# Two spacer buffers in turn between gathers, and row sums laid evenly over the four 32-row parts

## The chip, the cores and the metric

The kernel runs on all 8 cores of one Trainium2 chip. The batch of 2048 rows is split into 8 parts of 256, and each core computes its part from its own copies of all tables and weights; the cores exchange nothing. The time is the device time of the slowest core in microseconds (us), and the time of a kernel is the median over its runs.

## The reference, cut to what matters

```python
# ids (2048, 40); tbl_f (rows_f, 64); param (64, 780, 64); W_top1 (796, 512); W_top2 (512, 256); W_top3 (256, 1)
e = stack([tbl_f[ids[:, f]] for f in range(40)], axis=1)     # 2048 x 40 x 64, f32
p, q = e[:, rowidx], e[:, colidx]                            # the 780 pairs i < j
z = einsum('bie,fie,bif->bi', p, param, q)                   # 2048 x 780
h = concatenate([z, dense_ctx], axis=1)                      # 796 wide
h = maximum(h @ W_top1 + b_top1, 0)
h = maximum(h @ W_top2 + b_top2, 0)
y = h @ W_top3
```

Each pair (i, j) has its own 64 x 64 matrix: a row of one embedding goes through it and is multiplied with the other embedding and summed. All is in float32.

## The kernel before, in words

The 40 fields are grouped into 20 **couples** F of two fields. Four of them (0, 1, 2 and 4) have small tables, which are loaded whole and looked up by matmuls with one-hot rows (lines 401 to 407). The other 16 are **gathered**: POOL issues four indirect DMAs for each (two blocks of 128 rows, two fields), so 64 in all, numbered here from 0. Couple 7 has the gathers 12 to 15, couple 9 the gathers 20 to 23, couple 10 the gathers 24 to 27. They land in a ring of seven stages. PE then **turns** a couple (line 415, two transposes), and ACT copies it from PSUM to `pT` and `p4` (lines 319 and 325).

The pairs are worked off in 105 **items** in a fixed order. For an item, PE multiplies weights with `pT` into a ring of three places of the PSUM tensor `T` (`bilinear`, line 435; four matmuls, or two for the items of kind single, each recorded as two passes since the values are float32), and DVE multiplies the result with `p4` into a ring of 12 places, `prod` (lines 372 and 377). The product then has to be summed over its rows: `reduce`, line 462, multiplies it with a constant selection matrix, so that the sums of one item land in four rows (two for a single) of `z`. Such a matmul writes 32 of the 128 rows of `z`, one of the four **parts**, and two of them (`h` 0 and 1) make an item (one makes a single). Items are summed in 13 **bursts** of 5 to 9 items, numbered here from 0; a burst is put into PE's queue three items behind its last item. Bursts 0 to 11 fill `z` three times over (a group of four bursts each), and ACT takes `z` away behind each group (`take_z`). The last burst writes another tensor (line 452). Then come the three layers.

SyncE (SP) loads the weights of the items in chunks of four, 0.5 MB each, into a ring of 32 places; the chunk of items 44 to 47 waits until PE is done with 16 items. Directly behind it in SP's queue stand all the loads for the layers (lines 271 to 273): seven of 0.26 MB, one of 0.5 MB, one small.

POOL does nothing but gather. From the fourth gather on, a small addition on a scratch tensor, the **spacer**, stands between two gathers:

```python
if done > SPACED_FROM:
    pool.tensor_tensor(spacer[:, :], spacer[:, :], spacer[:, :], ALU.add).then_inc(spacer_ready, 1)
    pool.wait_ge(spacer_ready, 1 + done - SPACED_FROM)
```

PE works strictly through its own queue. It turns couple 7 before item 9, couple 8 before item 13, couple 9 before item 17 and couple 10 before item 22; a turn waits for the couple's four gathers (`gathered`).

Of the kernel before, what the change touches and what calls it, by code (L numbers as in the profile page):

```python
# [9 lines left out]
ALU = mybir.AluOpType  # L10
# [3 lines left out]
P = 128  # L14
# [50 lines left out]
NI = len(ITEMS)  # L65


def plan_sums():


    places, taken, half_free, g = [], 0, None, 0
    for item in ITEMS:
        if g < 3 and item.kind == "single" and half_free:
            places.append((g, half_free[0], half_free[1] + 2))
            half_free = None
            continue
        if g < 3 and taken == GROUP_ITEMS:
            g, taken, half_free = g + 1, 0, None
        if g == 3:
            places.append((g, [(n % LAST_QUADRANTS, ROWS_PER_SLOT * (n // LAST_QUADRANTS)) for n in (2 * taken, 2 * taken + 1)]))  # L80
        else:
            places.append((g, taken % 4, ROWS_PER_SLOT * (taken // 4)))
            if item.kind == "single":
                half_free = places[-1][1:]
        taken += 1
    return places


PLACES = plan_sums()
FULL_GROUPS = 3  # L90
W1_BLOCKS = 2 * FULL_GROUPS + 1
FIRST_LAST = min(n for n in range(NI) if PLACES[n][0] == FULL_GROUPS)
FIRST_ITEM = [min(n for n in range(NI) if max(f // 2 for f in ITEMS[n].fields) >= F) for F in range(COUPLES)]
CHUNKS = [(0, 2), (2, 4)] + [(a, min(a + 4, NI)) for a in range(4, NI, 4)]
GROUP_ENDS = [max(n for n in range(NI) if PLACES[n][0] == g) + 1 for g in range(FULL_GROUPS)] + [NI]
# [14 lines left out]

def burst_of(n):
    return next(x for x, (a, b) in enumerate(BURSTS) if a <= n < b)


def build(B, CTX, table_rows, H1, H2):
# [26 lines left out]
    with ctx:  # L142
        def sb(name, shape, dt=F32):
            return ctx.enter_context(nc.sbuf_tensor(name, shape, dt))
# [32 lines left out]
        spacer = sb("spacer", [P, SPACER])  # L177
# [62 lines left out]
        closes = {burst_of(max(n for n in range(NI) if PLACES[n][0] == g)): g for g in range(FULL_GROUPS)}  # L240
# [37 lines left out]
        @block.gpsimd  # L278
        def _(pool):
            pool.memset(spacer[:, :], 0.0).then_inc(spacer_ready, 1)  # L280
            pool.wait_ge(spacer_ready, 1)
            pool.wait_ge(idx_loaded, 16)
            done = 0
            for n, F in enumerate(GATHERED_COUPLES):
                if n >= STAGES:
                    pool.wait_ge(turned, n - STAGES + 1)
                for c in range(BLOCKS):
                    for x in range(2):
                        f = 2 * F + x
                        pool.indirect_dma_start(  # L290
                            out=stage[:, n % STAGES, c, x, :], out_offset=None, in_=tables[f][:, :],
                            in_offset=bass.IndirectOffsetOnAxis(ap=idx[:, c, ORDER[f]:ORDER[f] + 1], axis=0),
                        ).then_inc(gathered[n % STAGES], 16)
                        done += 1
                        if done > SPACED_FROM:
                            pool.tensor_tensor(spacer[:, :], spacer[:, :], spacer[:, :], ALU.add).then_inc(spacer_ready, 1)  # L296
                            pool.wait_ge(spacer_ready, 1 + done - SPACED_FROM)

        @block.scalar
        def _(act):  # L300
# [27 lines left out]
            def take_z(g):  # L328
                act.wait_ge(reduced, 1 + burst_of(max(n for n in range(NI) if PLACES[n][0] == g)))
                act.copy(zs[:, g, :], z[:, :]).then_inc(z_taken, 1)  # L330
# [61 lines left out]
        def _(pe):  # L392
# [46 lines left out]
            def reduce(x):  # L439
# [4 lines left out]
                for n in range(a, b):  # L444
                    g, *place = PLACES[n]
                    values = prod[:, n % PROD_RING, :, :, :]
                    if g == FULL_GROUPS:
                        for t, (v, row) in enumerate(place[0]):
                            first = all(v != u for m in range(FIRST_LAST, n) for u, _ in PLACES[m][1]) and (
                                t == 0 or v != place[0][0][0])  # L450
                            for h in range(2):
                                mm = pe.matmul(z_last[32 * v:32 * v + 32, :], sel_quad(row), values[:, h, t, :],  # L452
                                               start=(first and h == 0), stop=(n == b - 1), skip_group_check=True)
                        continue
                    v, row = place
                    first = all(PLACES[m][:2] != (g, v) for m in range(n))
                    if first and n >= GROUP_ITEMS:
                        pe.wait_ge(z_taken, g)
                    last = all(PLACES[m][:2] != (g, v) for m in range(n + 1, NI))
                    single = ITEMS[n].kind == "single"  # L460
                    for h in range(1 if single else 2):
                        mm = pe.matmul(z[32 * v:32 * v + 32, :], sel_single(row) if single else sel_quad(row),  # L462
                                       values[:, h, :, :].rearrange("p t b -> p (t b)"), start=(first and h == 0),
                                       stop=(last and h == (0 if single else 1)))
# [131 lines left out]
```

## Time and profile before

| | us |
|---|---|
| median of 3 runs | 228.04 (228.01 to 228.37) |
| the profiled execution, its own time | 227.98 |
| its span in the slowest core (core 6) | 226.4 |
| spans of the 8 cores | 224.1 to 226.4 |
| PE busy (matmuls) | 203.2 |
| DVE busy | 132.8 |
| POOL busy | 95.7 |
| ACT busy | 45.0 |

Engines are PE (TensorE), DVE (VectorE), ACT (ScalarE), POOL (GpSimd) and SP (SyncE). Times inside the profile count from the first instruction of a core, and all rows are of core 6 if no other is named. The busy times are sums over the whole span. The chain of waits tells what the end depended on: it is followed back from the last instruction, at each step to what released it. The granted clock is a share of 2.4 GHz, which is one of two levels; the other is 1.2 GHz.

### The profile page before, as it was taken

What the parts mean: (1) busy time and instruction counts of PE and PEld (TensorE: products, weight loads), DVE (VectorE), ACT (ScalarE), POOL (GpSimd) and SP (SyncE); (2) the same over time, 40 slices, a digit from 0 to 9 for tenths busy, and PEclk for the clock granted to TensorE, in tenths of its full rate; (3) what the DMA queues carried; (4) which work ended last, traced back from release to release, by engine and by line L of the source; (5) the groups of instructions that cost most, each with busy time, mean ns of one, the idle gap of its engine ahead of it and who ended that gap; (6) DMA issues with size and microseconds to landing.
All of it is one profiled execution on the core that took longest, in us unless ns stands there. A gap on an engine that the chain in (4) does not pass through costs nothing.

```text
span 226.4 us, 4168 instructions; the slowest of 8 cores (224.1 to 226.4 us)
## 1 busy us (share of the span) xinstructions
PE 203.2 (90%) x1470; PEld 125.5 (55%) x1470; DVE 132.8 (59%) x139; ACT 45.0 (20%) x119; POOL 95.7 (42%) x130
## 2 busy tenths in 40 slices
PE   7799991996089999999999999999999999999996
PEld 5476460544063647547473755737474756638683
DVE  1894974329024867909596695929677795914000
ACT  3336280303030330313030303210030300000022
POOL 2777575757666666666575757520000000000000
PEclk9699999599758999999999999999999999999999
DMA  5999543014953241513343241503000000000000
GB/s 104 277 294 334 199 109 110 13 30 141 284 208 110 74 143 20 191 20 104 110 107 110 83 133 35 185 9 116 3 0 3 0 0 0 4 0 3 0 0 0
DMA packets 9102, 20.75 MB, mean 92 GB/s; under 512 B 2301, under 2 KB 2574, under 8 KB 9082
## 3 DMA queue, kind: packets, MB, share of 16 engines
q1 hardware_dynamic: 6570, 18.19, 24.3%
q0 software_dynamic: 2048, 2.10, 5.4%
q10 hardware_dynamic: 464, 0.19, 0.7%
q8 instruction: 12, 0.20, 0.3%
q14 instruction: 8, 0.07, 0.1%
HBM read 20.48 MB, written 0.00 MB: 90 GB/s over the span
## 4 chain that ended last, share of the span: by engine, by line
PE 61%; POOL 15%; issue 11%; DVE 6%; DMA 4%; DVEq 0%; ACT 0%; POOLq 0%; ACTq 0%
PE T L435 31%; PE z L462 20%; POOL stage L290 10%; DVE prod L377 6%; POOL spacer L296 5%; DMA stage<-tbl,idx 3%; PE turn L473 2%; PE T L473 2%; PE T L452 2%; PE turn L415 1%; PE T L512 1%; DMA idx<-ids 1%; PE T L518 0%; PE turn L476 0%; PE T L476 0%
## 5 line engine op out<-in xcount | busy, mean ns | idle before, releaser
L377 DVE TENSOR_TENSOR prod<-T,p 128x1024 f32<-128x1024 f32 x95 | 110.6, 1218 | 64.6 <-PE T L435 59.1
L435 PE MATMUL T<-pT,w 64*128 64x256 f32 x780 | 107.5, 405 | 3.1 <-DVE prod L377 2.7
L435 PEld LDWEIGHTS T<-pT,w 64*128 64x128 f32 x780 | 77.2, 193 | 31.1 <-issue 26.2
L290 POOL DMA_INDIRECT stage<-tbl,idx x64 | 62.7, 979 | 50.8 <-POOL spacer L296 46.9
L462 PE MATMUL z<-prod,consts_sb 128*32 128x512 f32 x380 | 49.7, 604 | 0.0
L296 POOL TENSOR_TENSOR spacer<-spacer 128x200 f32<-128x200 f32 x61 | 32.6, 534 | 1.3
L462 PEld LDWEIGHTS z<-prod,consts_sb 128*32 128x32 f32 x380 | 14.4, 111 | 29.1 <-issue 29.1
L319 ACT COPY pT<-turn 128x256 f32<-128x256 f32 x17 | 6.3, 372 | 119.2 <-PE turn L415 107.4
L325 ACT COPY p<-turn 32x256 f32<-32x256 f32 x68 | 24.7, 363 | 0.8
L415 PE MATMUL turn<-consts_sb,stage 128*128 128x128 f32 x28 | 6.6, 319 | 13.9 <-DMA stage<-tbl,idx 13.9
L360 DVE TENSOR_SCALAR onehot<-looked_ids_sb,row_of_sb 128x512 f32<-128x512 f32 x32 | 16.1, 575 | 3.0 <-ACT looked_ids_sb L311 3.0
L405 PE MATMUL turn<-onehot,looked_tables 125*64 125x256 f32 x96 | 13.5, 426 | 1.9 <-DVE onehot L360 1.9
L415 PEld LDWEIGHTS turn<-consts_sb,stage 128*128 128x128 f32 x28 | 3.0, 150 | 20.2 <-issue 20.2
L405 PEld LDWEIGHTS turn<-onehot,looked_tables 125*64 125x64 f32 x96 | 8.4, 151 | 6.7 <-issue 4.5
L330 ACT COPY zs<-z 128x512 f32<-128x512 f32 x3 | 1.8, 586 | 36.5 <-PE z L462 36.5
L372 DVE TENSOR_TENSOR prod<-T,pT 128x512 f32<-128x512 f32 x10 | 6.8, 683 | 2.9 <-PE T L435 2.9
L473 PE MATMUL turn<-zs,w_sb 128*128 128x256 f32 x24 | 5.9, 388 | 0.0
L473 PE MATMUL T<-zs,w_sb 128*128 128x256 f32 x24 | 5.7, 379 | 0.0
L435 PE MATMUL T<-q_last,w 64*128 64x256 f32 x20 | 5.0, 388 | 0.5 <-DVE prod L377 0.5
L473 PEld LDWEIGHTS turn<-zs,w_sb 128*128 128x128 f32 x24 | 4.4, 190 | 1.8 <-issue 1.2
L482 PE MATMUL turn<-prod 128*128 128x256 f32 x10 | 3.8, 556 | 1.6 <-DVE prod L379 1.6
L473 PEld LDWEIGHTS T<-zs,w_sb 128*128 128x128 f32 x24 | 4.6, 190 | 0.6
(37 smaller groups left out, 47.1 us busy)
## 6 DMA issues: line engine op xcount, KB each, us to landing
w<-param SPq DMA_DIRECT2D x25, 512.0 KB, 3.6
looked_tables<-tbl SPq DMA_DIRECT2D x8, 224.0 KB
w_sb<-w SPq DMA_DIRECT2D x7, 256.0 KB, 6.9
stage<-tbl,idx POOLq DMA_INDIRECT x64, 2.9
w<-param SPq DMA_DIRECT2D x2, 256.0 KB, 6.1
w_sb<-w SPq DMA_DIRECT2D x1, 512.0 KB, 8.3
looked_tables<-tbl SPq DMA_DIRECT2D x8, 26.0 KB
w<-param SPq DMA_DIRECT2D x1, 128.0 KB, 3.1
```

The source lines that it names most:

```text
L290: pool.indirect_dma_start(out=stage[:, n % STAGES, c, x, :], out_offset=None, in_=tables[f][:, :], in_offset=bass.IndirectOffsetOnAxis(ap= ...
L296: pool.tensor_tensor(spacer[:, :], spacer[:, :], spacer[:, :], ALU.add).then_inc(spacer_ready, 1)
L319: act.copy(pT[:, F, :], values).then_inc(p_ready, 1)
L325: copied = act.copy(p4[to:to + HALF, F // 2, h, :], values[E * x + HALF * h:E * x + HALF * (h + 1), :])
L360: dve.tensor_scalar(onehot[:, i % ONEHOTS, :], looked_ids[:, n, :], row_of[:, t:t + 1], None, ALU.is_equal).then_inc(onehot_made, 1)
L372: dve.tensor_tensor(to[:, :, 0, :], sums[:, :, 0, :], pT[:, k:k + 1, :].broadcast_to([P, 2, B]), ALU.mult).then_inc(prod_ready, 1)
L377: dve.tensor_tensor(to, sums, ps, ALU.mult).then_inc(prod_ready, 1)
L405: mm = pe.matmul(to[E * x:E * (x + 1), :], looked_tables[0:SLICE_ROWS, 2 * n + x, t, :], onehot[0:SLICE_ROWS, i % ONEHOTS, B * x:B * (x + 1)],
L415: mm = pe.transpose(to[:, P * c:P * (c + 1)], stage[:, n % STAGES, c, :, :].rearrange("p x e -> p (x e)"), ident)
L435: mm = pe.matmul(T[:, ring(n) + WIDE * t + B * h:ring(n) + WIDE * t + B * (h + 1)], w[rows, n % W_ITEMS, P * h:P * (h + 1)], values, start ...
L462: mm = pe.matmul(z[32 * v:32 * v + 32, :], sel_single(row) if single else sel_quad(row), values[:, h, :, :].rearrange("p t b -> p (t b)"), ...
L473: mm = pe.matmul(h1_sums[m], w1[:, k, P * m:P * (m + 1)], zs[:, k // 2, B * (k % 2):B * (k % 2 + 1)], start=(k == 0 and m % 2 == 0), stop= ...
```

## The change

Two things are changed.

**Spacers.** The scratch tensor gets two halves, used in turn. POOL no longer waits for the spacer that it has just issued. It waits ahead of a spacer for the one before the last, which was the last to use this half. A gather behind a spacer has no wait. Of POOL's queue, before:

```order
7 L290 DMA stage<-tbl,idx 128x64 x3
8 L296 TENSOR_TENSOR spacer<-spacer 128x200
9 L290 DMA stage<-tbl,idx 128x64 [waits spacer_ready]
10 L296 TENSOR_TENSOR spacer<-spacer 128x200
11 L290 DMA stage<-tbl,idx 128x64 [waits spacer_ready]
```

and now:

```order
7 L332 DMA stage<-tbl,idx 128x64 x3
8 L342 TENSOR_TENSOR spacer<-spacer 128x200
9 L332 DMA stage<-tbl,idx 128x64
10 L342 TENSOR_TENSOR spacer<-spacer 128x200
11 L332 DMA stage<-tbl,idx 128x64
12 L342 TENSOR_TENSOR spacer<-spacer 128x200 [waits spacer_ready]
13 L332 DMA stage<-tbl,idx 128x64
```

The wait moved from the gather to the spacer, and the pattern of rows 12 and 13 goes on to the last gather.

**Sums.** `plan_sums` lays the items of a burst over the four parts by how full each is in this burst, instead of item by item in turn over the group, and `plan_order` issues the matmuls of a burst one part after the other (0 1 2 3 0 1 2 3) where both matmuls of an item stood in a row before (0 0 1 1 2 2 3 3). Number and size of the matmuls and the bursts stay. The rows of W1 are laid out on the host to match. Matmuls for each part, and their order, in the bursts of 9 items or with an uneven share (all others have 4 4 4 2, 4 4 3 4 or 4 4 4 4 both before and after):

```
burst  matmuls  parts before  parts after  order before        order after
3      18       4 4 4 6       4 4 4 6      330011223300112233  012301230123012333
4      15       4 3 4 4       4 4 4 3      001223300112233     012301230123012
5      15       4 5 4 2       4 4 4 3      001122330011122     012301230123012
7      17       3 4 4 6       4 4 4 5      33001122330112233   01230123012301233
9      15       4 3 4 4       4 4 4 3      001122330012233     012301230123012
11     17       4 5 4 4       4 4 4 5      00112233001122331   01230123012301233
```

In PE's queue the bursts stand where they stood. The first burst of the second and third group waited for ACT's copy of `z` once for each part, and now does so once. Burst 4, before:

```order
186 L435 MATMUL T<-pT,w 128x256 x3
187 L462 MATMUL z<-prod,consts_sb 32x512 [waits prod_ready,z_taken]
188 L462 MATMUL z<-prod,consts_sb 32x512
189 L462 MATMUL z<-prod,consts_sb 32x512 [waits z_taken] x2
190 L462 MATMUL z<-prod,consts_sb 32x512
191 L462 MATMUL z<-prod,consts_sb 32x512 [waits z_taken]
192 L462 MATMUL z<-prod,consts_sb 32x512 x9
193 L435 MATMUL T<-pT,w 128x256 [waits prod_ready]
```

and now:

```order
186 L480 MATMUL T<-pT,w 128x256 x3
187 L500 MATMUL z<-prod,consts_sb 32x512 [waits prod_ready,z_taken]
188 L500 MATMUL z<-prod,consts_sb 32x512 x14
189 L480 MATMUL T<-pT,w 128x256 [waits prod_ready]
```

Fifteen matmuls both times, between the same neighbours; three waits are gone.

The diff, cut to its core:

```diff
@@ spacers
-        spacer = sb("spacer", [P, SPACER])
+        spacer = sb("spacer", [P, 2, SPACER])
...
                         if done > SPACED_FROM:
-                            pool.tensor_tensor(spacer[:, :], spacer[:, :], spacer[:, :], ALU.add).then_inc(spacer_ready, 1)
-                            pool.wait_ge(spacer_ready, 1 + done - SPACED_FROM)
+                            made = done - SPACED_FROM
+                            if made > 2:
+                                pool.wait_ge(spacer_ready, made - 1)
+                            space = spacer[:, made % 2, :]
+                            pool.tensor_tensor(space, space, space, ALU.add).then_inc(spacer_ready, 1)
@@ sums
+def plan_sums():
+    places, used, half_free = {}, [0] * 4, None
+    for a, b in BURSTS:
+        if a in GROUP_ENDS:
+            used, half_free = [0] * 4, None
...
+        load = [0] * 4
+        for n in sorted(range(a, b), key=lambda n: ITEMS[n].kind):
+            single = ITEMS[n].kind == "single"
+            if single and half_free:
+                places[n], half_free = (half_free[0], half_free[1] + 2), None
+            else:
+                v = min((v for v in range(4) if used[v] < SLOTS), key=lambda v: (load[v], used[v], v))
+                places[n] = (v, ROWS_PER_SLOT * used[v])
+                used[v] += 1
+                if single:
+                    half_free = places[n]
+            load[places[n][0]] += 1 if single else 2
+    return places
...
+def plan_order(x):
+    parts = [[] for _ in range(4)]
+    for n in range(*BURSTS[x]):
...
+            v, row = PLACES[n]
+            parts[v] += [(n, v, h, None, row) for h in range(1 if ITEMS[n].kind == "single" else 2)]
+    return [part[i] for i in range(max(map(len, parts))) for part in parts if i < len(part)]
...
-                    if first and n >= GROUP_ITEMS:
-                        pe.wait_ge(z_taken, g)
+                if g and a == GROUP_ENDS[g - 1] and g < FULL_GROUPS:
+                    pe.wait_ge(z_taken, g)
...
+                for i, (n, v, h, t, row) in enumerate(plan_order(x)):
+                    last = b == GROUP_ENDS[g] and all(u != v for _, u, *_ in plan_order(x)[i + 1:])
+                    values = prod[:, n % PROD_RING, h, :, :]
...
+                        mm = pe.matmul(z[32 * v:32 * v + 32, :], sel_single(row) if ITEMS[n].kind == "single" else sel_quad(row),
+                                       values.rearrange("p t b -> p (t b)"), start=v not in begun, stop=last)
+                    begun.add(v)
```

## Rows read from the trace of the kernel before

**Rows 1.** The page: span, busy time, the ended chain, and DVE's costliest group.

```profile
span 226.4 us, 4168 instructions; the slowest of 8 cores (224.1 to 226.4 us)
PE 203.2 (90%) x1470; PEld 125.5 (55%) x1470; DVE 132.8 (59%) x139; ACT 45.0 (20%) x119; POOL 95.7 (42%) x130
PE 61%; POOL 15%; issue 11%; DVE 6%; DMA 4%; DVEq 0%; ACT 0%; POOLq 0%; ACTq 0%
L377 DVE TENSOR_TENSOR prod<-T,p 128x1024 f32<-128x1024 f32 x95 | 110.6, 1218 | 64.6 <-PE T L435 59.1
```

**Rows 2.** The chain in order of time: start us, us, what.

```profile
53.30 0.96 POOL stage L290
54.26 0.02 issue
54.28 0.54 POOL spacer L296
54.82 0.02 issue
54.84 0.02 POOLq L297
54.86 0.72 issue
55.58 7.41 DMA stage<-tbl,idx
62.99 0.14 issue
...
63.78 5.42 PE T L435 x24
...
80.15 0.37 PE turn L415 x2
...
102.35 2.79 PE T L435 x24
```

**Rows 3.** Timeline of PE: start us, us, instruction, count, [idle before, releaser].

```profile
32.01 0.41 PE L415 MATMUL turn<-consts_sb,stage 128*128 128x128 f32 x2 [0.26 <-DMA stage<-tbl,idx]
32.35 2.43 PE L435 MATMUL T<-pT,w 64*128 64x256 f32 x20
40.06 0.66 PE L415 MATMUL turn<-consts_sb,stage 128*128 128x128 f32 x2 [5.28 <-DMA stage<-tbl,idx]
40.65 3.79 PE L435 MATMUL T<-pT,w 64*128 64x256 f32 x16
44.36 4.19 PE L462 MATMUL z<-prod,consts_sb 128*32 128x512 f32 x28
48.48 2.00 PE L435 MATMUL T<-pT,w 64*128 64x256 f32 x16
50.41 0.44 PE L415 MATMUL turn<-consts_sb,stage 128*128 128x128 f32 x2
...
63.12 0.66 PE L415 MATMUL turn<-consts_sb,stage 128*128 128x128 f32 x2 [8.34 <-DMA stage<-tbl,idx]
...
39.64 0.66 PE L415 MATMUL turn<-consts_sb,stage 128*128 128x128 f32 x2 [3.87 <-DMA stage<-tbl,idx]
```

The last of these rows is the turn of couple 7 in core 5.

**Rows 4.** Stretches: us, busy (count) of each engine, granted clock, DMA share, GB/s.

```profile
40.00:46.30 6.30, 6.24 (x34) 3.50 (x35) 2.45 (x2) 1.82 (x5) 4.09 (x6) 0.57 0.09 17
46.30:54.00 7.70, 7.26 (x62) 4.37 (x56) 4.18 (x4) 1.72 (x5) 5.15 (x7) 1.00 0.31 81
63.10:70.20 7.10, 7.08 (x38) 4.63 (x42) 3.19 (x3) 1.82 (x5) 4.66 (x7) 0.56 0.37 124
```

**Rows 5.** Timeline of POOL: the unspaced gathers, gather 15 and gather 23.

```profile
7.05 1.28 POOL L290 DMA_INDIRECT stage<-tbl,idx  x1 [0.30 <-issue]
8.63 1.18 POOL L290 DMA_INDIRECT stage<-tbl,idx  x1 [0.31 <-issue]
...
37.37 0.96 POOL L290 DMA_INDIRECT stage<-tbl,idx  x1 [0.77 <-POOL spacer L296]
38.34 0.53 POOL L296 TENSOR_TENSOR spacer<-spacer 128x200 f32<-128x200 f32 x1
...
55.58 0.96 POOL L290 DMA_INDIRECT stage<-tbl,idx  x1 [0.77 <-POOL spacer L296]
```

**Rows 6.** Timeline of SP around 53 us: one chunk of weights, then the layers' loads.

```profile
53.30 0.33 SPq L256 DMA_DIRECT2D w<-param  x1
53.67 3.58 SPq L271 DMA_DIRECT2D w_sb<-w  x7
```

**Rows 7.** Core 5, the one gather issued at 37.03: issue to landing.

```profile
DMA to landing us min/median/max: 2.5/2.5/2.5
```

**Rows 8.** Timeline: bursts 4, 5, 7, 8 and 11, and DVE around burst 6.

```profile
108.37 3.68 PE L462 MATMUL z<-prod,consts_sb 128*32 128x512 f32 x30
...
120.09 4.54 PE L462 MATMUL z<-prod,consts_sb 128*32 128x512 f32 x30
...
146.51 5.34 PE L462 MATMUL z<-prod,consts_sb 128*32 128x512 f32 x34
...
160.12 3.68 PE L462 MATMUL z<-prod,consts_sb 128*32 128x512 f32 x32
...
199.10 4.51 PE L462 MATMUL z<-prod,consts_sb 128*32 128x512 f32 x34
...
138.65 2.36 DVE L377 TENSOR_TENSOR prod<-T,p 128x1024 f32<-128x1024 f32 x2 [3.18 <-PE T L435]
```

More of the change, by code:

```diff
@@ L65, with plan_groups @@
 NI = len(ITEMS)
[L68 to L75, printed above, removed]
-            continue
[L77 to L84, printed above, removed]
+def plan_groups():
+    ends, taken, half_free = [], 0, False
+    for n, item in enumerate(ITEMS):
+        if len(ends) == FULL_GROUPS:
+            break
+        if item.kind == "single" and half_free:
+            half_free = False
+            continue
+        if taken == GROUP_ITEMS:
+            ends, taken, half_free = ends + [n], 0, False
+        half_free = half_free or item.kind == "single"
         taken += 1
-    return places
-PLACES = plan_sums()
+    return ends + [NI]
 FULL_GROUPS = 3
 W1_BLOCKS = 2 * FULL_GROUPS + 1
-FIRST_LAST = min(n for n in range(NI) if PLACES[n][0] == FULL_GROUPS)
+GROUP_ENDS = plan_groups()
+FIRST_LAST = GROUP_ENDS[FULL_GROUPS - 1]
 FIRST_ITEM = [min(n for n in range(NI) if max(f // 2 for f in ITEMS[n].fields) >= F) for F in range(COUPLES)]
 CHUNKS = [(0, 2), (2, 4)] + [(a, min(a + 4, NI)) for a in range(4, NI, 4)]
-GROUP_ENDS = [max(n for n in range(NI) if PLACES[n][0] == g) + 1 for g in range(FULL_GROUPS)] + [NI]
 def plan_bursts():
@@ L108, with group_of @@
 BURSTS = plan_bursts()
+def group_of(n):
+    return sum(n >= end for end in GROUP_ENDS)
+def plan_sums():
[3 more added lines that the diff above has]
+            used, half_free = [0] * 4, None
+        if a >= FIRST_LAST:
+            for n in range(a, b):
+                m = 2 * (n - FIRST_LAST)
+                places[n] = [(x % LAST_QUADRANTS, ROWS_PER_SLOT * (x // LAST_QUADRANTS)) for x in (m, m + 1)]
+            continue
+        load = [0] * 4
[11 more added lines that the diff above has]
+    return places
+PLACES = plan_sums()
 def burst_of(n):
     return next(x for x, (a, b) in enumerate(BURSTS) if a <= n < b)
+def plan_order(x):
+    parts = [[] for _ in range(4)]
+    for n in range(*BURSTS[x]):
+        if ITEMS[n].kind == "last":
+            for t, (v, row) in enumerate(PLACES[n]):
+                parts[v] += [(n, v, h, t, row) for h in range(2)]
+        else:
+            v, row = PLACES[n]
+            parts[v] += [(n, v, h, None, row) for h in range(1 if ITEMS[n].kind == "single" else 2)]
+    return [part[i] for i in range(max(map(len, parts))) for part in parts if i < len(part)]
 def build(B, CTX, table_rows, H1, H2):
```

33 lines of the change are left out of this document (10 added, 23 removed).

## The prediction, made before the changed kernel ran

> **What bounds the kernel now.** I read the page first [rows 1]: PE is busy 90% of the span and the ended chain gives PE 61%, but also 15% to POOL and 4% to a DMA. In the chain in order of time [rows 2] POOL and DMA stand alone from 4.4 to 63.0 us: gather, spacer, issue, gather, at a pace of 2.28 us, and last the landing of one gather, issued at 55.58 and landed 7.41 us later. From 63.12 us on the chain runs over PE to the end at 226.4. So there are two stages: until 63 us gathers set the time, and then PE for 163.3 us.
>
> The PE timeline [rows 3] shows where the gathers bite. PE waits three times for a couple: 0.26 us at 32.01, 5.28 us at 40.06 (couple 7, whose last gather is number 15 counted from 0) and 8.34 us at 63.12 (couple 9, last gather number 23). Later turns wait for no gather. Behind both long waits the granted clock was low for a time: 0.57 over 40.0 to 46.3 and 0.56 over 63.1 to 70.2, so for the most part at the 1.2 GHz level, against 1.00 (2.4 GHz) between [rows 4]. That is a second price of a wait: 16 passes of `T` took 3.79 us after the first wait and 2.00 later, 24 passes took 5.42 us after the second against 2.79 in the bulk [rows 2, 3].
>
> **Part 1, the spacers of POOL.** Before, the next gather starts 0.77 us after each spacer, since it waits for it; the first four gathers, with no spacer between, stand 0.30 or 0.31 us apart, whatever they took (0.94 to 1.28) [rows 5]. After the change the wait is on a spacer two back, long done. What a gather after an unwaited spacer needs has no row. Bounds: 0.02 us, the gap from a gather to its spacer, and 0.77, if none of it is due to the wait. I take 0.30, because the constant gap behind another POOL instruction, in front of the same kind of instruction, is the nearest row. The pace is then 0.96 + 0.02 + 0.53 + 0.30 = 1.81 us, 0.47 less than 2.28. The spacers themselves, 0.53 us each, stay.
>
> Gather 15 has 12 spacers ahead of it, so it starts at 37.37 - 12 x 0.47 = 31.7 and not 37.37. PE's turn of couple 7 comes 2.69 us behind that issue [rows 3, 5], so at 34.4 at the earliest. PE itself is there at 32.35 + 2.43 - 0.26 = 34.5. The 5.28 us wait goes, and with it the half clock behind it.
>
> Now the second wait. From turn 7 at 40.06 to SP's load of weights at 53.30 it is 13.24 us; at full clock it is 1.8 less for the 16 passes, 0.5 for the sums (4.19 against 3.68 for a burst of the same fullest part) and 0.2 for the turn (0.66 against 0.44) [rows 3, 6, 8], so 10.75. That load waits only for PE's 16th item; it comes at 34.5 + 10.75 = 45.25, and the nine other loads (first layer, second layer, small) directly behind [rows 6]. PE gets to turn 9 1.5 us later (54.78 against 53.30), at 46.75. Gather 23 starts at 55.58 - 20 x 0.47 = 46.2. So it still falls into the loads: 0.9 us behind the first instead of 2.3. How long it takes has two bounds: 2.5 us, as gather 15 in core 5 with queues near empty, and 7.4, as now [rows 2, 7]. What stands ahead of it decides, by my estimate: now the first load's 0.52 MB and four of 0.26 (seven are issued in 3.58 us), so 1.57 MB, were issued ahead, and cost 7.41 - 2.5 = 4.9 us; then the first and two of the others stand ahead, 1.05 MB, so 3.3 us, and it lands in 5.8. That is at 52.0, and turn 9 follows 0.1 later, at 52.1. PE has waited 5.4 us, near the 5.28 that was followed by half clock, so I leave the price of the half clock behind turn 9 as it is. Turn 9 moves from 63.12 to 52.1: **11.0 us**.
>
> What is late next: couple 10's gathers are issued by 53.5 and PE turns it 17 us behind turn 9 (80.15 against 63.12 [rows 2]); even 7 us to land leaves slack, and later ones have more. The ring of seven stages then holds POOL back for some gathers, at no price, as nobody waits for them. POOL's wait is now in front of a spacer, with one gather behind it, and it is met when POOL comes to it.
>
> A rule speaks for a shorter landing. The row shows 7.41 us in the loads, against 2.5 without. The Trainium skill ("DMA: Bandwidth & Descriptors", Queues, rings and completion order) says that each DMA engine takes turns between queues packet by packet. By that a gather would hardly queue behind SP's loads, and would land as soon as without them; this trace disagrees with its 7.41 us. The sum by it would be some 3 us and the half clock better, which is the first rival's time.
>
> **Part 2, the sums.** A sum matmul writes one 32-row part. The timelines of the bursts [rows 8] fit one rule: a burst takes the matmuls of its fullest part times 0.85 us plus 0.25. Fullest 4: 3.68 us, with 15 or 16 matmuls alike (30 and 32 passes). Fullest 5: 4.54 and 4.51. Fullest 6: 5.34. So parts run beside each other, each in its own order, and what lies in a row (0 0 1 1 or 0 1 2 3) costs nothing that I can see. By the table of parts in the section on the change, the fullest part goes from 5 to 4 in burst 5 (4.54 to 3.68, 0.86 us) and from 6 to 5 in burst 7 (5.34 to 4.51, as burst 11, 0.83). Burst 3 keeps its 6, burst 11 its 5, all others their 4. Both bursts lie in the PE stage, where DVE has used up its `T` by their end (idle 3.18 us around the end of burst 6, and 59.1 us in all waiting for PE [rows 1, 8]), so all of it counts: **1.7 us**. Three waits for `z_taken` go at each of two bursts; burst 4, which has them, takes the same 3.68 us as burst 8, so nothing. The order within a burst is worth at most what is over 8 passes of 0.43, 0.25 us a burst.
>
> **The sum.** 11.0 + 1.7 = 12.7 us. The profiled execution took 227.98 us, 1.5 over its span, and the median of the runs is 228.04, so I use it as it is: 227.98 - 12.7 = **215.3 us**, 5.6% less.
>
> **The rivals.**
> 1. *The loads are not met, no wait at turn 9.* If the gap is 0.25 us or less (nearer to the 0.02 of a queued spacer), or PE is 1 us later, gather 23 is issued before the load and lands in 2.7 us, about when PE is there. Core 6 would turn 9 at 46.75, and core 5, which comes to turn 7 at 39.64 - 3.87 = 35.8 [rows 3] instead of 34.5, at 48.0. The rest is 163.3 less 1.7, and less the half clock (2.6 us: 24 passes in 5.42 instead of 2.79), 159.0. So 48.0 + 159.0 + 1.5 = 208.5. For it: it is near, as 0.9 us over 20 gathers is 0.045 each. Against: 0.30 is constant. Chance 0.23.
> 2. *Part of the gap stays*, 0.53 us, midway between 0.30 and 0.77, pace 2.04: turn 7 comes at 37.2 and the loads at 48.0; gather 23 is issued at 50.8 and meets them as deep as now, so turn 9 is at 58.3. Gain 4.8 + 1.7: 221.5. Chance 0.13.
> 3. *The change doesn't do what it says.* The 0.77 us is POOL's own preparation of a gather, not the wait; only the sums gain: 226.3. For it: the wait ends 0.04 us behind the spacer and issue takes 0.72 [rows 2]. Against: between unspaced gathers it is 0.30. Chance 0.08.
> 4. *Slower.* In order 0 1 2 3 each matmul changes the part, which pairs of halves did not. If a change of part breaks the overlap in PE's queue, 12 bursts pay. It turns the sign from 12.7 / 12 = 1.1 us a burst, 4.7 instead of 3.6. If the two passes of a matmul no longer overlapped with the next but one after the other (16 x 0.43 = 6.9 us), it would be 215.3 + 12 x 3.3 = 255. Against: every second matmul changes the part before, too, and the bursts still show fourfold overlap. Chance 0.04.
> 5. *The order is worth its bound*, 12 x 0.25 = 3.0: 212.3. Here a rule bears: the Trainium skill ("TensorE: Matmul & The Clock Gate", Part 3: Packing small matmuls) has matmuls start and end strictly in program order. Taken strictly it would make a burst of eight pairs 8 x 3 x 0.43 = 10.3 us before and 6.9 after, a gain of some 41 us; the row with 3.68 us disagrees. Chance 0.02.
>
> **How the numbers follow.** Forecast 0.50 (its own range 212.5 to 217.5: landing 3.5 to 7.4 us), rivals as said. The range of 207.5 to 222 leaves out rivals 3, 4 and the low edge of the first. 0.2% is about what a measurement can tell from no change. Faster: 0.50 + 0.23 + 0.13 + 0.02, and 0.05 of rival 3, 0.93; same 0.03, of rival 3 with the sums' gain gone; slower 0.04.
>
> **What the profile after would show.** POOL's gap behind a spacer 0.30 us and pace 1.81; turn 7 at 34.5 with no wait; turn 9 at about 52 with a wait near 5 us; bursts 5 and 7 at 3.68 and 4.51 and the others as they are; from turn 9 to the end 161.6. Wrong if the gap is over 0.4, if turn 9 is not waited for, or if any burst with a fullest part of 4 leaves 3.7.

## The result, and the profile after

The changed kernel takes 209.35 us (median of 4 runs, 209.23 to 209.58), the kernel before 228.02 beside it. The ratio is 0.918 (95% interval 0.9164 to 0.9195): 18.7 us less, where 12.7 were forecast. The profiled execution took 209.23 us, 1.5 over its span of 207.7 in core 1. The time lies inside the range of 207.5 to 222.0, but outside the forecast's own range of 212.5 to 217.5. It is 0.9 us from the first rival's 208.5: the loads were not met by couple 9's last gather, and turn 9 did not wait. Of every kernel here some executions are several per cent longer than the rest; the ratios leave these out.

The page after, to be read against [rows 1] (all rows of after are of core 1 if no other is named):

```profile
span 207.7 us, 4160 instructions; the slowest of 8 cores (206.7 to 207.7 us)
...
PE 196.4 (95%) x1470; PEld 119.5 (58%) x1470; DVE 134.5 (65%) x139; ACT 44.9 (22%) x119; POOL 95.1 (46%) x130
...
PE 77%; DVE 9%; issue 9%; DMA 2%; SPq 1%; DVEq 1%; ACT 0%; ACTq 0%
```

POOL, 15% of the chain before, is gone from it. POOL's busy time is what it was (95.1 against 95.7 us): only the idle time between its instructions shrank. POOL's timeline, for [rows 5]: start us, us, instruction, idle before.

```profile
5.41 0.95 POOL L332 DMA_INDIRECT stage<-tbl,idx  x1 [0.27 <-issue]
...
28.53 0.96 POOL L332 DMA_INDIRECT stage<-tbl,idx  x1 [0.16 <-POOL spacer L342]
...
40.18 0.96 POOL L332 DMA_INDIRECT stage<-tbl,idx  x1 [0.16 <-POOL spacer L342]
41.16 0.53 POOL L342 TENSOR_TENSOR spacer<-spacer 128x200 f32<-128x200 f32 x1
41.85 0.96 POOL L332 DMA_INDIRECT stage<-tbl,idx  x1 [0.16 <-POOL spacer L342]
```

Behind a spacer the gap is 0.16 us, less than the 0.27 between two gathers with none between. The pace is 41.85 - 40.18 = 1.67 us, 0.61 less than before and not 0.47. The rows at 28.53 and 41.85 are gathers 15 and 23; gather 23 was forecast at 46.2.

PE's timeline answers to [rows 3], SP's to [rows 6], and the windows to [rows 4] (us, busy and count of PE, PEld, DVE, ACT, POOL, granted clock, DMA share, GB/s):

```profile
33.37 2.43 PE L480 MATMUL T<-pT,w 64*128 64x256 f32 x20
36.00 0.41 PE L460 MATMUL turn<-consts_sb,stage 128*128 128x128 f32 x2 [0.21 <-ACT p L370]
36.34 2.00 PE L480 MATMUL T<-pT,w 64*128 64x256 f32 x16
38.27 3.63 PE L500 MATMUL z<-prod,consts_sb 128*32 128x512 f32 x28
...
48.06 0.44 PE L460 MATMUL turn<-consts_sb,stage 128*128 128x128 f32 x2
48.43 2.86 PE L480 MATMUL T<-pT,w 64*128 64x256 f32 x24
```

```profile
43.05 3.92 SPq L298 DMA_DIRECT2D w<-param  x2
47.02 3.61 SPq L313 DMA_DIRECT2D w_sb<-w  x7
```

```profile
36.00:42.00 6.00, 6.00 (x48) 2.67 (x50) 4.00 (x4) 1.82 (x5) 5.28 (x9) 1.00 0.37 107
...
48.00:54.00 6.00, 6.00 (x56) 3.38 (x58) 5.09 (x5) 1.82 (x5) 5.31 (x8) 1.00 0.97 257
```

Turn 7 waits 0.21 us for a copy of ACT, and turn 9 waits for nothing; the 24 passes behind it take 2.86 us at a granted clock of 1.00, where they took 5.42 at about 0.56 before. SP puts its last chunk of weights in at 46.6 (the second of the two in the row that begins at 43.05), 4.8 us behind gather 23; before, gather 23 came 2.3 us behind it. So the gather lands ahead of the backlog, at about 44.2 (2.3 us behind its issue), and is ready some 4 us before PE is. By core, turn 9 lies at 47.95 to 49.23; from there to the end it is 159.6 us in core 1 and 158.4 in core 6, where the first rival had 159.0.

The waits for gathers are not all gone. Couple 10's last gather is issued at 48.51 in core 1, 1.9 us behind the load, and is in time (turn 10 at 56.72). Couple 11's, issued at 55.17, is not: its turn waits 1.14 us in core 1, the slowest core.

```profile
63.26 0.41 PE L460 MATMUL turn<-consts_sb,stage 128*128 128x128 f32 x2 [1.14 <-issue]
```

This row names no releaser; in cores 0 and 2, where the same turn waits 0.36 and 0.46 us, it is a gather. Core 4 waits 0.26 us for couple 10. The 1.14 us are nearly the whole difference between the 159.6 of core 1 and the 158.4 of core 6.

The bursts, for [rows 8] (3, 5, 6, 7 and 8):

```profile
77.84 5.36 PE L500 MATMUL z<-prod,consts_sb 128*32 128x512 f32 x36
...
103.19 3.63 PE L500 MATMUL z<-prod,consts_sb 128*32 128x512 f32 x30
...
115.47 3.64 PE L500 MATMUL z<-prod,consts_sb 128*32 128x512 f32 x32
...
128.66 4.50 PE L500 MATMUL z<-prod,consts_sb 128*32 128x512 f32 x34
...
141.44 3.64 PE L500 MATMUL z<-prod,consts_sb 128*32 128x512 f32 x32
```

Burst 5 went from 4.54 to 3.63 and burst 7 from 5.34 to 4.50, as the rule of the fullest part says. Burst 3, which keeps its fullest part of 6, went from 5.34 to 5.36; the others behind turn 9 are 0.01 to 0.05 us shorter.

One thing moved the wrong way. The 32 one-hot rows, which DVE writes early for the four looked-up couples, cost it 2.1 us more. The page's groups before and after (busy us, mean ns of one | idle before):

```profile
L360 DVE TENSOR_SCALAR onehot<-looked_ids_sb,row_of_sb 128x512 f32<-128x512 f32 x32 | 16.1, 575 | 3.0 <-ACT looked_ids_sb L311 3.0
```

```profile
L405 DVE TENSOR_SCALAR onehot<-looked_ids_sb,row_of_sb 128x512 f32<-128x512 f32 x32 | 18.2, 641 | 3.2 <-issue 3.2
```

PE comes to turn 7 later for it: at 36.0 (median of the eight cores) where it was there at 34.7 before. I mean by that the start of the turn less its wait.

### The profile page after: what moved, and what is told of

Its sections match the earlier page's. It is cut to its first block, busy times and chain, and to the rows that moved or that the text cites. A ratio compares the mean times of both kernels' runs of the same rounds, so it can differ in the third digit from the quotient of the medians.

```text
span 207.7 us, 4160 instructions; the slowest of 8 cores (206.7 to 207.7 us)
## 1 busy us (share of the span) xinstructions
PE 196.4 (95%) x1470; PEld 119.5 (58%) x1470; DVE 134.5 (65%) x139; ACT 44.9 (22%) x119; POOL 95.1 (46%) x130
## 4 chain that ended last, share of the span: by engine, by line
PE 77%; DVE 9%; issue 9%; DMA 2%; SPq 1%; DVEq 1%; ACT 0%; ACTq 0%
PE T L480 37%; PE z L500 21%; DVE prod L422 9%; PE turn L450 7%; PE turn L511 3%; PE T L511 2%; DMA looked_tables<-tbl 2%; PE turn L460 2%; PE T L497 2%; PE z L450 2%; PE T L550 2%; SPq L291 1%; PE T L556 0%; PE turn L514 0%; PE T L514 0%
## 5 line engine op out<-in xcount | busy, mean ns | idle before, releaser
L480 PE MATMUL T<-pT,w 64*128 64x256 f32 x780 | 103.0, 392 | 3.1 <-DVE prod L422 1.9
L480 PEld LDWEIGHTS T<-pT,w 64*128 64x128 f32 x780 | 74.4, 186 | 29.8 <-issue 25.8
L332 POOL DMA_INDIRECT stage<-tbl,idx x64 | 61.7, 964 | 12.9 <-POOL spacer L342 9.0
L500 PE MATMUL z<-prod,consts_sb 128*32 128x512 f32 x380 | 47.1, 595 | 0.0
L500 PEld LDWEIGHTS z<-prod,consts_sb 128*32 128x32 f32 x380 | 12.1, 109 | 28.1 <-issue 28.1
L405 DVE TENSOR_SCALAR onehot<-looked_ids_sb,row_of_sb 128x512 f32<-128x512 f32 x32 | 18.2, 641 | 3.2 <-issue 3.2
L450 PE MATMUL turn<-onehot,looked_tables 125*64 125x256 f32 x96 | 14.1, 428 | 2.5 <-issue 1.6
L450 PEld LDWEIGHTS turn<-onehot,looked_tables 125*64 125x64 f32 x96 | 7.8, 151 | 8.5 <-issue 6.8
L460 PE MATMUL turn<-consts_sb,stage 128*128 128x128 f32 x28 | 6.1, 298 | 1.4 <-issue 1.1
```

The lines of the kernel that those rows point to most:

```text
L332: pool.indirect_dma_start(out=stage[:, n % STAGES, c, x, :], out_offset=None, in_=tables[f][:, :], in_offset=bass.IndirectOffsetOnAxis(ap= ...
L405: dve.tensor_scalar(onehot[:, i % ONEHOTS, :], looked_ids[:, n, :], row_of[:, t:t + 1], None, ALU.is_equal).then_inc(onehot_made, 1)
L450: mm = pe.matmul(to[E * x:E * (x + 1), :], looked_tables[0:SLICE_ROWS, 2 * n + x, t, :], onehot[0:SLICE_ROWS, i % ONEHOTS, B * x:B * (x + 1)],
L460: mm = pe.transpose(to[:, P * c:P * (c + 1)], stage[:, n % STAGES, c, :, :].rearrange("p x e -> p (x e)"), ident)
L480: mm = pe.matmul(T[:, ring(n) + WIDE * t + B * h:ring(n) + WIDE * t + B * (h + 1)], w[rows, n % W_ITEMS, P * h:P * (h + 1)], values, start ...
```

## The experiments

Where cores are named, their spans are those of the profiled execution.

**The spacers alone, and the sums alone.**

```diff
# e1: the kernel before, with the lines under "spacers" in the diff of the change, and no others
# e2: the changed kernel, with
-                            if made > 2:
-                                pool.wait_ge(spacer_ready, made - 1)
                             space = spacer[:, made % 2, :]
                             pool.tensor_tensor(space, space, space, ALU.add).then_inc(spacer_ready, 1)
+                            pool.wait_ge(spacer_ready, 1 + made)
```

> The kernel before with the two spacer buffers alone; sums as before. Theory: the two parts add up, and the sums give 0.86 + 0.87 us in bursts 5 and 7 and 0.05 us in each other one for their order, 2.2 us. So 209.35 + 2.2 = 211.5 us. Rival, the parts depend on each other (the shorter bursts only fill time that is there without the gathers' wait): 209.4. Rival, order is worth nothing: 211.1. Bursts 3.68, 4.54 and 5.34 us as before, POOL's gap behind a spacer 0.16.

> The changed kernel, but POOL waits for each spacer as before. Theory: turn 9 stays at 63.1 us, bound by gather 23, and only what lies behind it counts: bursts 5 and 7 (1.7) and ten bursts with 0.05 each (0.5). 228.0 - 2.2 = 225.8 us. Rival, order worth nothing: 226.3. Rival, the even share brings a wait on DVE behind the shorter bursts: over 227.

Measured: the spacers alone 211.75 us (ratio 0.9286, 0.9262 to 0.931), the sums alone 225.85 (0.9912, 0.9884 to 0.994). The kernel before is at 228.14 beside both. So 16.4 us belong to the spacers and 2.3 to the sums, and 16.4 + 2.3 is the whole gain of 18.7: within their intervals (some 0.6 us each way) the parts add. In the traces the sums give 2.0 us: from turn 9 to the end it is 160.4 us in seven cores of the first kernel and 158.4 in the undelayed cores of the changed one. That is the 0.91 and 0.84 of bursts 5 and 7, and at most 0.05 in each of the others. The second kernel keeps the new buffers and only waits for each spacer as before, and its turn 9 is bound by the gathers again (waits of 7.8 to 10.2 us). So the wait is what the difference between 0.77 and 0.16 us came from, and the third rival falls.

**No spacers at all.**

```diff
-WARM_UP, SPACED_FROM, SPACER = 5, 3, 200
+WARM_UP, SPACED_FROM, SPACER = 5, 64, 200
```

> The changed kernel with no spacers at all. Theory of the shared port (a one-hot row of DVE takes 0.48 us alone and 0.73 to 0.75 beside a spacer; 19 of 32 are hit, 5 us in all, of which some 3 on PE's path to turn 7): all one-hot rows 0.48 us, turn 7 at 33 to 34 instead of 36 to 37, and 206.5 us. Rival, the longer one-hot rows come from the gathers or from other cores' DMA: they stay at 0.73, and 209.3. Rival, gathers without space between them get in each other's way (landing over 7 us in the early loads, turns 5 to 8 wait): over 211. POOL's pace 1.2 to 1.3 us.

Measured: 255.5 us (253.2 to 256.2 in six runs), slower than before. None of the written theories has this mechanism. Cores 0 to 3 end at 203.0 to 204.8, faster than any of the changed kernel, with at most three of the 32 one-hot rows over 0.55 us. Cores 4 to 7 end at 243 to 252. In core 5, DVE's timeline has long waits early on, for signals that the profile gives to another core or an unknown queue, though the cores exchange nothing:

```profile
25.09 0.50 DVE L405 TENSOR_SCALAR onehot<-looked_ids_sb,row_of_sb 128x512 f32<-128x512 f32 x1 [6.06 <-remote]
...
35.26 0.49 DVE L405 TENSOR_SCALAR onehot<-looked_ids_sb,row_of_sb 128x512 f32<-128x512 f32 x1 [9.68 <-remote]
...
44.00 0.49 DVE L405 TENSOR_SCALAR onehot<-looked_ids_sb,row_of_sb 128x512 f32<-128x512 f32 x1 [8.25 <-remote]
```

In that stretch POOL of the same core issues gathers without a break:

```profile
20.27 0.94 POOL L332 DMA_INDIRECT stage<-tbl,idx  x1 [0.27 <-issue]
21.48 0.94 POOL L332 DMA_INDIRECT stage<-tbl,idx  x1 [0.27 <-issue]
22.69 0.95 POOL L332 DMA_INDIRECT stage<-tbl,idx  x1 [0.27 <-issue]
```

The pace is 1.21 us. Behind these waits ACT of the same core waits once for 25.5 us, with as little cause in the core. The spacers thus do something: without them four of the cores stall. Why those four, and on what, no row says.

**A longer spacer.**

```diff
-WARM_UP, SPACED_FROM, SPACER = 5, 3, 200
+WARM_UP, SPACED_FROM, SPACER = 5, 3, 350
```

> The changed kernel with spacers of 350 instead of 200 elements, by an estimate from 0.53 us for 200 some 0.32 us longer, a pace of 2.0 us. Gather 23 is then issued at 48.2 us, about 0.5 us behind the first load of the burst of loads (47.3 to 47.8). Theory of the backlog: it lands 5 to 6 us after issue, turn 9 at 54 instead of 49.2, and the half clock follows: 209.35 + 5 + 2 = 216.5 us. Rival, gathers only come later by their own pace (6.4 us less the 5 us of slack): 211.

Measured: 220.42 us (0.9676, 0.9648 to 0.9705), and neither theory holds. The pace was 1.92 us as meant, but the loads were not met: gather 23 had landed 7 to 11 us before turn 9. What was late was PE itself. In core 3:

```profile
L405 DVE TENSOR_SCALAR onehot<-looked_ids_sb,row_of_sb x32: 473/484/1606, 7.5 to 40.6; 128x512 f32<-128x512 f32 x32
```

```profile
48.00 0.41 PE L460 MATMUL turn<-consts_sb,stage 128*128 128x128 f32 x2 [0.21 <-ACT p L370]
...
60.06 0.44 PE L460 MATMUL turn<-consts_sb,stage 128*128 128x128 f32 x2
```

The first row gives the shortest, median and longest one-hot row in ns: 473, 484, 1606. Half of them are as short as without a neighbour, others take three times as long, and the last starts at 40.6 us, where it was 28.6 in core 1 of the changed kernel. PE comes to turn 7 12 us late. So POOL's addition holds up a one-hot row of DVE that it meets, and the longer it is the worse.

**The backlog of loads, met on purpose.** The changed kernel, waiting for its own spacer behind ten of the gathers (numbers 13 to 22):

```diff
                             pool.tensor_tensor(space, space, space, ALU.add).then_inc(spacer_ready, 1)
+                            if 14 <= done <= 23:
+                                pool.wait_ge(spacer_ready, 1 + made)
```

> The changed kernel, but POOL again waits for its spacer behind ten gathers, 13 to 22, which lie between the last one-hot rows and couple 9's last gather; so the one-hot rows are not touched. Each wait costs 0.77 - 0.16 = 0.61 us: gather 23 is issued at 41.8 + 6.1 = 47.9 us, up to 1.3 us behind the first load of the burst of loads (46.5 to 47.8). Theory of the backlog: it lands 5 us or more after issue, turn 9 at about 53.5 instead of 48 to 49, and with half clock behind it in some cores: 213.5 to 217 us. Rival, no backlog, only a later gather: landing in 2.7 us, turn 9 at 50.8, 211.5 us.

Measured: 218.8 us (0.9605, 0.9569 to 0.964), 9.4 more than the changed kernel. The profiled execution took 227.69 us, but only cores 4 and 5 are long in it, and core 3 is not. Core 3, SP, POOL and PE:

```profile
46.40 0.33 SPq L298 DMA_DIRECT2D w<-param  x1
46.77 3.27 SPq L313 DMA_DIRECT2D w_sb<-w  x7
```

```profile
48.18 0.96 POOL L332 DMA_INDIRECT stage<-tbl,idx  x1 [0.77 <-POOL spacer L342]
```

```profile
55.53 0.66 PE L462 MATMUL turn<-consts_sb,stage 128*128 128x128 f32 x2 [7.65 <-DMA stage<-tbl,idx]
56.12 4.21 PE L482 MATMUL T<-pT,w 64*128 64x256 f32 x18
```

Turn 9 is line 462 here. Gather 23 is issued 1.8 us behind the first load and lands at 55.4, 7.2 later; PE waits 7.65 us and then runs slow (18 passes in 4.21 us). The cores differ in how far behind the load their gather is, and the landing follows: 0.7 us behind it takes 5.9 to 6.7 us (cores 0, 2, 5 and 6), 1.1 behind 6.2 (core 4), 1.8 behind 7.2 and 7.4 (cores 3 and 1), and 2.3 behind 7.8 (core 7). It doesn't grow further: in the kernel before, where cores 1 and 2 issue it 3.5 and 3.7 us behind the load, it takes 7.4 and 7.3. The same gather issued 4.8 us ahead of the load, in the changed kernel, takes 2.3.

Cores 4 and 5 of this execution end at 220.1 and 226.1 us, the others at 214.6 to 216.6. They have waits like those of the kernel without spacers, though the pace is 1.67 us by then. Core 5, ACT:

```profile
69.03 0.37 ACT L366 COPY pT<-turn 128x256 f32<-128x256 f32 x1 [11.42 <-remote]
```

A second one, of 14.54 us, ends at 113.1, and core 4 has one of 13.0. So the pace of the changed kernel is not free of these stalls in every execution.

**The layers' loads taken away, in the kernel before.** They are put four chunks of weights later:

```diff
-                if c == 12:
+                if c == 16:
```

> The kernel before, with the nine loads for the layers moved from behind the chunk of items 44 to 47 to behind the chunk of items 60 to 63, 16 items of PE later. Theory: couple 9's last gather then meets one chunk only and lands in about 3 us instead of 7.4, so turn 9 is at 58.7 and not 63.1: 223.5 us. Rival, the chunk of weights alone holds it back: 227 to 228. Nothing else moves, as the layers need their weights at 203 us.

Measured: 226.52 us (0.9937, 0.9918 to 0.9956), a gain of 1.4 against the 228 beside it, near the rival. Turn 9 did come 5 us earlier, at 57.1 to 58.2, and gather 23 landed in 2.3 to 3.3 us. But POOL at 2.28 us a gather was then the next to be late. Core 0:

```profile
57.70 0.41 PE L415 MATMUL turn<-consts_sb,stage 128*128 128x128 f32 x2 [3.20 <-DMA stage<-tbl,idx]
...
76.05 0.66 PE L415 MATMUL turn<-consts_sb,stage 128*128 128x128 f32 x2 [2.61 <-DMA stage<-tbl,idx]
76.64 2.08 PE L435 MATMUL T<-pT,w 64*128 64x256 f32 x8
```

```profile
76.00:82.00 6.00, 5.95 (x26) 2.31 (x27) 1.22 (x1) 1.82 (x5) 4.30 (x6) 0.50 0.34 95
```

In this core the third wait, for couple 11, puts PE at half clock (0.50 in the window) once more; all eight cores have this wait, of 1.3 to 2.6 us. The backlog alone is worth little while POOL's pace stays; the pace alone takes both.

**The order in a burst.** The changed kernel, with both matmuls of an item in a row again and the even parts kept:

```diff
-    return [part[i] for i in range(max(map(len, parts))) for part in parts if i < len(part)]
+    return [m for i in range(0, max(map(len, parts)), 2) for part in parts for m in part[i:i + 2]]
```

> The changed kernel with its even parts, but with two matmuls of a part in a row (0 0 1 1 2 2 3 3), so the order alone is undone. Theory: bursts take 3.68 instead of 3.63 us, and 12 x 0.05 = 0.6 us: 209.9 us. Rival, the 0.05 come from something else: 209.35.

Measured: 210.2 us (0.9223, 0.9197 to 0.9248), whose interval overlaps that of the changed kernel. The trace is finer than the total: bursts 5, 6, 7 and 8 are

```profile
102.13 3.66 PE L500 MATMUL z<-prod,consts_sb 128*32 128x512 f32 x30
...
114.44 3.68 PE L500 MATMUL z<-prod,consts_sb 128*32 128x512 f32 x32
...
127.67 4.54 PE L500 MATMUL z<-prod,consts_sb 128*32 128x512 f32 x34
...
140.48 3.68 PE L500 MATMUL z<-prod,consts_sb 128*32 128x512 f32 x32
```

that is 0.03 to 0.04 us longer each. From turn 9 to the end it is 158.8 us in five cores, against the 158.4 of the changed kernel, so the order is worth some 0.4 us, of the 3.0 that its bound allowed; the even parts do the rest.

**A short spacer; a short spacer that is waited for.** The additions have 64 elements instead of 200: in the first kernel all of them, unwaited; in the second only the first ten, and waited for.

```diff
# e8
-WARM_UP, SPACED_FROM, SPACER = 5, 3, 200
+WARM_UP, SPACED_FROM, SPACER = 5, 3, 64
# e9
-                            space = spacer[:, made % 2, :]
+                            space = spacer[:, made % 2, 0:64 if done <= 13 else SPACER]
                             pool.tensor_tensor(space, space, space, ALU.add).then_inc(spacer_ready, 1)
+                            if done <= 13:
+                                pool.wait_ge(spacer_ready, 1 + made)
```

> The changed kernel with spacers of 64 instead of 200 elements, some 0.3 us shorter by the difference between 200 and 350 elements (0.25 us). Theory of the shared port: a hit one-hot row takes at most 0.5 us more and mostly less than now, PE turns couple 7 about 1 us earlier, 208.2 us. Against it stands what the kernel with no spacer showed, stalls of 6 to 10 us in which PE and DVE wait for each other's semaphores while POOL issues gathers back to back, in four cores. If those need gathers with nothing between, none is seen here; if they need a pace of 1.2 us or so, some are, and the time is over 215.

> The changed kernel, but the first ten spacers, those beside the one-hot rows, have 64 instead of 200 elements and are waited for as before; from the 14th gather on all is as in the changed kernel. POOL's pace there is 0.96 + 0.30 + 0.77 = 2.03 us, ten gathers 3.4 us later in all, so gather 15 is issued at about 32 and lands by 34.3, ahead of PE. Theory of the shared port: a hit one-hot row loses 0.13 us on average instead of 0.26, with fewer hits, and PE turns couple 7 up to 1.5 us earlier, at 34.5 to 35.5: 208.0 us. As there is time without POOL behind each spacer, and the pace is over 2 us, no core stalls as with 64 elements and no wait (245 us). Rival, short spacers as such bring the stalls: over 215. Rival, the slower gathers are late at turn 7 or 9: 209.5 or more.

Measured, first kernel: 245.0 us (242.6 to 249.0 in six runs). Cores 0 to 3 end at 204.4 to 206.7, cores 4 to 7 at 232 to 241 with the stalls of the kernel without spacers. The pace was 1.44 to 1.52 us. Second kernel: 214.86 us (0.9379, 0.9326 to 0.9432), no stalls of that kind, and the late gathers of its rival: its core 0

```profile
L407 DVE TENSOR_SCALAR onehot<-looked_ids_sb,row_of_sb x32: 468/475/749, 7.5 to 25.6; 128x512 f32<-128x512 f32 x32
```

```profile
37.02 0.52 PE L462 MATMUL turn<-consts_sb,stage 128*128 128x128 f32 x2 [4.09 <-DMA stage<-tbl,idx]
37.47 3.52 PE L482 MATMUL T<-pT,w 64*128 64x256 f32 x16
```

The one-hot rows are short (the group sums to 14.8 us busy on its page, against 18.2), and PE is at turn 7 at 34.1 (median of the cores) instead of 36.0. But the first ten gathers are at a pace above 2 us, gather 15 is issued at 33.4 instead of 28.5, and PE waits longer than it had gained, then pays the half clock (16 passes in 3.52 us). All eight cores wait for couple 10 too, 1.31 to 3.38 us.

**The changed kernel again**, as a measure for these on their own chip:

> The changed kernel itself, unchanged, beside the one with short and waited spacers on the same chip. 209.4 us; each core's one-hot rows at 0.73 to 0.75 us where a spacer lies beside them. Should the stalls of the kernels with a quicker POOL belong to this pace too, in some executions one or two cores of one die are 10 us and more longer than the others.

Measured: 210.07 us (0.9178, 0.913 to 0.9226). The waited short spacer is 4.8 us above it. In the profiled execution (210.96 us) seven cores wait 0.3 to 2.4 us for couple 10, most in core 5, where its last gather is issued 3.5 us behind the load. So the changed kernel passes the loads narrowly.

**A spacer that only writes.**

```diff
-WARM_UP, SPACED_FROM, SPACER = 5, 3, 200
+WARM_UP, SPACED_FROM, SPACER = 5, 3, 500
...
-                            pool.tensor_tensor(space, space, space, ALU.add).then_inc(spacer_ready, 1)
+                            pool.memset(space, 0.0).then_inc(spacer_ready, 1)
```

> The changed kernel with another operation as spacer: a memset of 500 elements (my estimate from the 0.43 us of the 400-element memset at the start: 0.53 us, as the addition of 200 takes), so that POOL's pace stays at about 1.67 us, while the spacer writes SBUF and reads nothing. In question is what holds up the one-hot rows of DVE, which take 0.48 us alone and 0.73 to 0.75 where an addition of POOL overlaps them. Theory, the shared access of DVE and POOL is locked as a whole by whoever is first, for writes too: rows that meet a memset take 0.73 to 0.75 us as before, the 32 of them sum to about 20.5 us, PE comes to the turn of couple 7 at about 35.9 us, and the time is that of the changed kernel, 209.3 to 210.1. Rival, only POOL's reads collide with DVE: all 32 rows take 0.48 us, their sum is about 15.6, PE comes to turn 7 some 1.5 us earlier (34.3), turn 9 follows at about 46.7, and the time is 208.0 to 208.5, unless gather 23 (issued at 41.9) is late for it, which its landing at 43.9 excludes.

Measured: 210.6 us (0.9229, 0.9201 to 0.9257). The one-hot rows are held up beside the memset as beside the addition (0.81 us for 0.48), and the memset is held up itself. The page's groups, and POOL's timeline in core 1:

```profile
L342 POOL MEMSET spacer<- 128x500 f32 x61 | 34.7, 569 | 0.0
...
L405 DVE TENSOR_SCALAR onehot<-looked_ids_sb,row_of_sb 128x512 f32<-128x512 f32 x32 | 19.9, 696 | 4.1 <-ACT looked_ids_sb L356 4.1
```

```profile
22.72 0.95 POOL L332 DMA_INDIRECT stage<-tbl,idx  x1 [0.16 <-POOL spacer L342]
23.67 0.53 POOL L342 MEMSET spacer<- 128x500 f32 x1
...
29.68 0.95 POOL L332 DMA_INDIRECT stage<-tbl,idx  x1 [0.16 <-POOL spacer L342]
30.63 0.74 POOL L342 MEMSET spacer<- 128x500 f32 x1
```

It takes 0.53 us alone and 0.74 in the stretch in which DVE writes one-hot rows. So a spacer that reads nothing collides as well, and POOL's reads alone are not the cause. Set side by side, the one-hot group (busy us on the page) and PE's arrival at turn 7 (median of eight cores, start of the turn less its wait) go together:

| kernel | spacer | one-hot group, us | PE at turn 7, us |
|---|---|---|---|
| short and waited | 64 added, pace over 2 | 14.8 | 34.1 |
| before | 200 added, pace 2.28 | 16.1 | 34.7 |
| the change | 200 added, pace 1.67 | 18.2 | 36.0 |
| memset | 500 written, pace 1.64 to 1.86 | 19.9 | 37.1 |
| longer | 350 added, pace 1.92 | 29.4 | 47.1 |

No version beat the changed kernel.

## Why the forecast was off and the range held

**The step that failed is the gap behind an unwaited spacer.** I took 0.30 us, the gap in front of a gather behind another gather, out of bounds of 0.02 and 0.77. It is 0.16, and so the pace 1.67 and not 1.81. Over 20 gathers that is 2.8 us of the 4.35 by which gather 23 came earlier than forecast (41.85 for 46.2). The rest has two parts that the prediction did not have: core 1 issues its fourth gather at 7.84 and core 6 of before at 8.63, and the gathers behind it took 0.96 us each, where several of the first had taken 1.13 before (0.65 us in all). The prediction knew that the whole outcome hung on 0.9 us, 0.045 a gather, and gave the other side 0.23. The nearest row by kind (a gather behind a POOL instruction) was not the nearest by cause: a spacer is an ordinary instruction, and the gap in front of the next one need not hold what two gathers in a row need. What the 0.16 us consists of, no run shows.

**PE was later than forecast, which went the same way.** The prediction had PE at turn 7 at 34.5, as in the trace before; it was 36.0 in the median core. The term that is missing is the one-hot rows, which the prediction put at nothing: POOL's additions, now denser, meet 19 of the 32 rows in core 1, against 12 in core 6 of before, and each that is met takes 0.73 us instead of 0.48. The five kernels in the table bear it out. This also moves SP's load, which waits for PE: 46.6 instead of 45.25. With all of this gather 23 was 4.8 us ahead of the load, not 0.9 behind. The gap alone would have put it at 46.2 - 2.8 = 43.4, ahead of the forecast load at 45.25; and with the later load alone it would have been ahead by 0.4.

**The landing in the backlog was sized well, but for a case that did not come.** I estimated 5.8 us for a gather 0.9 us behind the first load. With ten waits, gathers 0.7 us behind took 5.9 to 6.7, and one 2.3 behind took 7.8; with the loads moved away it took 2.3 to 3.3. So the loads do hold it, and longer the more of them stand ahead, up to between 7 and 8 us. The reckoning by bytes has no such limit, and the 7.3 us of a gather 3.7 us behind does not fit it. The forecast's 215.3 would have needed turn 9 at 52.1; with ten waits it was at 54.1 to 56.2 and the time 218.8.

**Added up**, slowest core against slowest core, turn 9 comes 15.1 us earlier (48.06 for 63.12), where 11.0 were forecast, and from there to the end it is 3.7 us less (159.6 for 163.3), where 1.7 were: the half clock of 2.6 and the sums with 2.0 are gained, and the 1.1 us for couple 11 are lost.

**What held.** From turn 7 to SP's load it is 10.64 us in seven cores and 10.71 in the eighth (10.75 in the sum). The wait and the half clock behind turn 7 are gone. From turn 9 to the end it is 158.4 to 159.6, and with the rival's turn at 48.0 its sum came to within 0.9 us. That it is so close is in part luck: core 5, from which the 48.0 was worked out, turned couple 9 at 49.21, and the wait of core 1 for couple 11 is not in the sum. The prediction's own 161.6 misses by the half clock behind turn 9 (2.6 us), which it had left in because it expected the wait. Couple 10 is in time but for 0.26 us in one core, couple 11 is not (1.14 us in core 1). Bursts 5 and 7 took 3.63 and 4.50 us for 3.68 and 4.51, bursts with a fullest part of 4 stay under 3.7, and no burst is slower but burst 3, by 0.02, so the fourth rival (the overlap broken) is out. The fifth rival's order is worth some 0.4 us and not 3.0: a bound was taken for a candidate. The second and third fell with the gap.

**A slip.** The row at 80.15 us that the prediction reads as couple 10's turn [rows 2] is couple 11's. Couple 10's, in core 6 of before, is this one of PE's timeline:

```profile
74.76 0.44 PE L415 MATMUL turn<-consts_sb,stage 128*128 128x128 f32 x2
```

It is 11.6 us behind turn 9 and not 17. The slack was smaller than I said. At the new pace it was just enough for couple 10 in seven cores and not for couple 11 in three; with PE early and the old pace it was short for couple 11 in every core, as the run with late loads showed.

## What to carry to other kernels

A spacer or any other filler need not be waited for by what follows it: two buffers in turn took 0.61 us from each of some 60 steps. But quicker is not always better: here a pace of 1.21 or 1.52 us made the kernel slower than before. Whether a chain's term is worth its own size or far more depends on what it just misses: here gathers that came 2 us behind a burst of loads paid 5 us and then a half clock, and a little more speed took nearly the whole of it at once, so ask on which side of the next transfer a step will fall. Before an engine off the path is made denser, look what it holds up in that stretch. And lay the sums of a burst evenly over the four parts: in all bursts here the fullest part set the time.

## What the runs showed of the hardware that was not expected

- **An addition or memset of POOL and a one-hot row of DVE hold each other up.** The row (a `TENSOR_SCALAR` of 128x512, in and out of SBUF) takes 0.48 us alone and 0.73 to 0.75 when an addition of 0.53 us overlaps it; with additions of 0.78 us it takes 1.6 us. POOL's side grows too: the addition from 0.53 to 0.58, the memset from 0.53 to 0.74. Beside gathers alone nearly all rows stay at 0.48 (no spacers, cores 0 to 3). The Trainium skill ("SBUF — State Buffer", Who interferes with whom) says that DVE and GpSimd share a pair of ports, and that a `tensor_scalar` in a two-port mode and GpSimd shut each other out for a whole instruction. The rows agree in that both sides grow, and that a spacer that only writes is no better. That each waits for the whole of the other they do not show: a row beside an addition of 0.78 us grows by 1.13. That the rows ran in such a mode is not itself in a trace.
- **Quicker gathers stalled four of the eight cores.** At paces of 1.21 and 1.44 to 1.52 us cores 4 to 7 end 26 to 49 us behind the others in the profiled executions, and each of the six executions of either kernel took over 242 us. In those cores DVE waits up to 15.3 us for signals that have no cause in the core, and ACT longer; cores 0 to 3 show none of it. At 1.67 us it is rare, but not absent: the profiled execution with ten waits has it in cores 4 and 5. One execution with pairs in a row (243.25 us, cores 4 and 5 long) and one with short waited spacers (238.84, cores 2 and 3 long) look alike, and have no trace. The cause stays open, and with it whether the pace itself, or the place of the cores, is part of it.
- **A gap behind an instruction depends on its kind and on the wait, not on the engine.** In front of a gather POOL is idle 0.77 us behind a waited spacer, 0.27 to 0.31 behind another gather and 0.16 behind an unwaited spacer or memset.
